# Twelve gather products instead of sixteen, with VectorE copies across rows for the turned half

## The chip, the cores and the metric

The kernel runs on one core of a Trainium2 chip. TensorE (PE) multiplies matrices, VectorE (DVE), ScalarE (ACT) and GpSimd (POOL) do the elementwise work, and SyncE (SP) issues the transfers. The metric is the device time of one execution in microseconds (us), lower is better.

## The reference, cut to what matters

256 tokens of 192 channels pass through a convolution-like attention layer, a causal attention layer, and then a mixture of eight experts, of which each token uses the two with the highest router scores:

```
logits = x @ router_W.T                 # 256 x 8
gate = softmax(logits); top 2 experts of each token
for e in range(8):                      # hidden widths 432 to 1584
    g, u = x @ gates[e].T, x @ ups[e].T
    out += w[:, e] * ((silu(g) * u) @ downs[e].T)
return x + out
```

## The kernel before, in words

Everything is written as explicit instruction streams for each engine, joined by semaphores; the order on an engine is the order in the code. The two attention layers come first. Then the router picks experts, and a dense expert stage takes up the last 40% of the time. Each expert works on the list of its tokens (up to 128 in the first pass).

Products on TensorE are done in fp16 halves: a value is held as an upper half and a lower half (the rest that the upper half left), and a product of two values takes three matmuls (upper x upper, lower x upper, upper x lower).

**The gather.** `zz` holds the normalised tokens as halves, 128 channels and then the last 64 (`REST`). `pick` is a 0/1 matrix for each expert that VectorE makes with sixteen comparisons (L684), four for each pair of expert group `g` and token block `t`, each four counted by the semaphore `pick`. The gather multiplies `zz` by `pick` (L997, 128x512 each): for each group of four experts and each of the two token blocks it makes four products into four PSUM banks: upper halves of the first 128 channels, upper|lower halves of the last 64 channels stacked on the 128 rows, lower halves of the first 128, and lower|upper halves of the last 64, which is the second one turned. The last 64 channels are wanted both ways round since gate weights lie on rows 0 to 63 and up weights on rows 64 to 127, and two half-height matmuls (L1036, L1038) run beside each other.

**From PSUM to SBUF.** ScalarE copies the banks of the first 128 channels into `zTe[:, z, 0]` (L457, semaphore `zTe_first`), VectorE those of the last 64 into `zTe[:, z, 1]` (L711, semaphore `zTe_second`). After the pair of the first group VectorE does the four small steps of `gates()` (L670 to L673), then the pair of the second group, then L717 and L718.

**The units.** The experts' hidden channels are worked through in 33 units of up to two chunks. `gate_up(u)` on TensorE makes the gate and up products (L1029 for the first channels, L1036 and L1038 for the last 64). It waits for both semaphores of group 0 at u=0 and of group 1 in expert 1, at u=2 (`gathered`). Behind it follow in turn: silu on ScalarE (L466), the product `hid` on VectorE (L727), its upper half on ScalarE (L450, `hid_upper`), its lower half on VectorE (L692, `hid_lower`). From u=3 on, `gate_up(u)` also waits for `hid_lower` of unit u-3, since three PSUM banks hold the up products in turn:

```python
if u >= 3 and n == 0:
    pe.wait_ge(sem("hid_lower"), u - 2)
```

**GpSimd at this place.** After the last `pick`, GpSimd makes the lower halves of the down weights unit by unit (`lower_down`, L301, a subtraction of two SBUF tensors), each released by a ScalarE cast (L439). The casts of units 0 and 1 are done early; that of unit 2 stands in ScalarE's queue behind the silu of unit 0.

A pass `n == 1` for lists of over 128 tokens is skipped with this data.

Of the kernel before, what the change touches and what calls it, by code (L numbers as in the profile page):

```python
# [19 lines left out]
F16 = mybir.dt.float16  # L20
# [6 lines left out]
P = 128  # L27
TOKENS = 256
SIDE = 16
DIM = 192  # L30
TC = TOKENS // P
# [35 lines left out]
PARTS = 3  # L67
DOWN_GROUPS = (0, 4, 6, 7)

GATHER_BANKS = ((0, 1, 2, 3), (4, 5, 6, 7))  # L70
REST = DIM - P

PLACED, SLOTW = 512, 448
# [30 lines left out]
def hybrid_kernel(nc, x, cst_d, wqkv0_d, rel_d, wproj0_d, wqkv1_d, wproj1_d, biases_d, router_d, gateup_d, down_d, out):  # L104
    with ExitStack() as ctx:
# [5 lines left out]
        def sem(name):  # L111
            if name not in sems:
                sems[name] = ctx.enter_context(nc.semaphore(name))
            return sems[name]
# [11 lines left out]
        def place(rows, *shape):  # L126

            n = int(np.prod(shape))
            got = early[0:rows, taken[0]:taken[0] + n]
            taken[0] += n  # L130
            assert taken[0] <= EARLY
            names = "abcd"[:len(shape)]
            return got.rearrange(f"p ({' '.join(names)}) -> p {' '.join(names)}", **dict(zip(names[1:], shape[1:])))
# [18 lines left out]
        sil = place(P, NH, 2, P)  # L152
        hid = place(P, NPROD, 2, P)

        zz = place(P, TC * (2 * P + 3 * REST) // 2).bitcast(F16).rearrange("p (t c) -> p t c", t=TC)
        rA = place(P, 3, TC, EXPERTS, EXPERTS)
        wrt = sb("wrt", [HALF, 2, EXPERTS])
        ones = sb("ones", [P, P])
# [45 lines left out]
        PS = ctx.enter_context(nc.psum_tensor("PS", [P, 8, 512], F32))  # L204
# [61 lines left out]
        @block.gpsimd  # L266
        def _(pool):
            g = nc.gpsimd
            g.memset(neg1[:], NEG).then_inc(sem("neg1_set"), 1)  # L269
            g.memset(ones[:], 1.0 / (TOKENS * GC)).then_inc(sem("ones_set"), 1)  # L270
            g.memset(negm[:], 0.0).then_inc(sem("negm_set"), 1)
            g.memset(V, 0.0).then_inc(sem("V_zero"), 1)
            pool.wait_ge(sem("V_zero"), 1)
            g.memset(V[:, :, :, HD:HD + 1], 1.0).then_inc(sem("V_set"), 1)
            pool.wait_ge(sem("cst_in"), 16)
            g.tensor_copy(identh[:], ident).then_inc(sem("identh_set"), 1)
            for t in range(TC):
                for at in (RHI, RLO):
                    g.tensor_copy(KS[:, t, :, at:at + 2 * SIDE],
                                  onehot[:, t, :].unsqueeze(1).broadcast_to([P, HEADS, 2 * SIDE])  # L280
                                  ).then_inc(sem("onehot_set"), 1)
            g.tensor_copy(identb[:], ident).then_inc(sem("identb_set"), 1)
            g.tensor_copy(sel[:], cst[:, C_ID:C_ID + HEADS].unsqueeze(2).broadcast_to([P, HEADS, P])
                          ).then_inc(sem("sel_set"), 1)
            g.tensor_copy(maskh[:, 0, :], cst[:, C_M:C_M + P]).then_inc(sem("mask_set"), 1)
            g.tensor_copy(maskh[:, 1, :], cst[:, C_MT:C_MT + P]).then_inc(sem("mask_set"), 1)
            g.tensor_copy(iotah[:], cst[:, C_IOTA:C_IOTA + P]).then_inc(sem("iota_set"), 1)

            def lower(p, m):

                e, c0, c1 = PIECES[p]
                pool.wait_ge(sem("upper"), PARTS * p + m + 1)
                g.tensor_tensor(wgateup[e][1][:, m, c0:c1], staged_piece(p)[:, m, :], wgateup[e][0][:, m, c0:c1], ALU.subtract  # L293
                                ).then_inc(sem("lower"), 1)

            def lower_down(u):

                e, j, nc_ = UNITS[u]
                w = CW[e]
                pool.wait_ge(sem("down_upper"), u + 1)  # L300
                g.tensor_tensor(wd_half[1][0:w, u % NDOWN, 0:nc_, :], wdown[e][:, j:j + nc_, :],  # L301
                                wd_half[0][0:w, u % NDOWN, 0:nc_, :], ALU.subtract).then_inc(sem("down_lower"), 1)

            pool.wait_ge(sem("L0_QT_ps"), NB)
            for at in (RHI, RLO):
                g.memset(QS[:, :, :, at:at + 2 * SIDE], 0.0).then_inc(sem("bias_zero"), 1)
            for p in range(4):
                for m in range(PARTS):
                    lower(p, m)
            lower(4, 0)  # L310

            pool.wait_ge(sem("L1_QS"), 2)
            for m in range(1, PARTS):
                lower(4, m)
            for p in (5, 6):
                for m in range(PARTS):
                    lower(p, m)

            pool.wait_ge(sem("zh"), 3)
            g.tensor_tensor(zz[:, :, P:2 * P], xn[:, :, 0:P], zz[:, :, 0:P], ALU.subtract).then_inc(sem("zl"), 1)  # L320
            g.tensor_tensor(zz[:, :, 2 * P + REST:2 * P + 2 * REST], xn[:, :, P:DIM], zz[:, :, 2 * P:2 * P + REST], ALU.subtract
                            ).then_inc(sem("zl"), 1)

            pool.wait_ge(sem("pick"), 2 * TC)
            for u in range(len(UNITS)):
                lower_down(u)
                if 3 <= u < 15 and u % 2:
                    lower(7 + (u - 3) // 6, (u - 3) // 2 % 3)
# [3 lines left out]
        def _(act):  # L332
# [89 lines left out]
            act.wait_ge(sem("L2_xT_ps"), 1)  # L422
            a.copy(xT[0:HALF, :, :], PS[0:HALF, 2, :].rearrange("p (c n) -> p c n", c=2)).then_inc(sem("L2_xT"), 1)
            act.wait_ge(sem("L2_xn"), TC)
            for c0, at in ((0, 0), (P, 2 * P), (P, 2 * P + 2 * REST)):
                n = P if c0 == 0 else REST
                a.copy(zz[:, :, at:at + n], xn[:, :, c0:c0 + n]).then_inc(sem("zh"), 1)
            act.wait_ge(sem("logit_shift"), 1)
# [57 lines left out]
        def _(dve):  # L486
# [188 lines left out]
            def expert_pass(n):  # L675
# [30 lines left out]
                    v.tensor_copy(placed[:, d % 2, :], bank16(4 + d % 2)[:, PLACED:PLACED + TOKENS]).then_inc(sem("yg"), 1)  # L706

                for g in range(2):
                    for z in range(2):
                        dve.wait_ge(sem("gather_ps"), 4 * n + 2 * g + z + 1)  # L710
                        v.tensor_copy(zTe[:, z, 1, g * 4:(g + 1) * 4, :],  # L711
                                      PS[:, GATHER_BANKS[g][2 * z + 1], :].rearrange("p (e s) -> p e s", e=4)
                                      ).then_inc(sem("zTe_second"), 1)
                    if n == 0 and g == 0:
                        gates()
                if n == 0:
# [45 lines left out]
        def _(pe):  # L762
# [221 lines left out]
            def expert_pass(n):  # L984
# [2 lines left out]
                    pe.wait_ge(sem("acc_done"), TC)  # L987
                for g in range(2):
                    if g == 0 and n == 0:
                        pe.wait_ge(sem("zh"), 3)  # L990
                        pe.wait_ge(sem("zl"), 2)
                    for t in range(TC):
                        pe.wait_ge(sem("pick"), 2 * TC * n + TC * g + t + 1)
                        for part in range(2):
                            first, rest = GATHER_BANKS[g][2 * part:2 * part + 2]
                            for bank, c0 in ((first, part * P), (rest, 2 * P + part * REST)):
                                ins = mm(PS[:, bank, :], zz[:, t, c0:c0 + P], pick[:, t, g * 4:(g + 1) * 4, :],  # L997
                                         start=(t == 0), stop=(t == TC - 1))
                            if t == TC - 1:
                                ins.then_inc(sem("gather_ps"), 1)  # L1000

                def gate_up(u):
# [156 lines left out]
```

## Time and profile before

| | us |
|---|---|
| median of 3 runs | 161.55 (161.26 to 162.07) |
| profiled execution, its own time | 162.63 |
| its span, first to last instruction | 160.8 |
| time outside the span | 1.83 |
| PE busy | 143.1 (89%) |
| VectorE busy | 83.7 (52%) |
| ScalarE busy | 91.4 (57%) |
| GpSimd busy | 81.5 (51%) |

The mean granted TensorE clock is 0.980 of full speed. The gather stands at 94.0 to 97.5 us of the span, the expert units behind it up to about 154. Shares of busy time are means over stages with different limits; what a change in one stage is worth is read in that stage, from the times of single instructions. Times are in us from the start of the span.

### The profile page before, as it was taken

To read this page: it belongs to the slowest core of one execution; us is meant where nothing else is said; L and a number is where in the kernel's file an instruction comes from. 1 tells how busy PE (TensorE), PEld (TensorE's weight loads), DVE (VectorE), ACT (ScalarE), POOL (GpSimd) and SP (SyncE) were. 2 spreads that over 40 slices of the span, in tenths; PEclk is the share of its full clock that TensorE was granted. 3 is DMA by queue.
4 is the path that set the end of the run, shared out by engine and by line. 5 is a ranking of instruction groups with operands and counts; after the bars stand their busy time and mean duration, and the time that the engine had idled before them with its cause. 6 is when DMAs were issued, how large, how long until landed. Compare 5 with 4: busy or idle time off the path is not lost.

```text
span 160.8 us, 4089 instructions
## 1 busy us (share of the span) xinstructions
PE 143.1 (89%) x1642; PEld 107.2 (67%) x1642; DVE 83.7 (52%) x228; ACT 91.4 (57%) x204; POOL 81.5 (51%) x83
## 2 busy tenths in 40 slices
PE   7899879877799899988897999999998999999940
PEld 3447665543456478666563548899998999999820
DVE  2540968652133245644128598557645755537450
ACT  3023899546726359558565386667665665566510
POOL 4930007937484009862754215899994654345300
PEclk9999999997899999999999999999999999999996
DMA  5999600299837900766301930000000000000001
GB/s 144 271 271 355 276 8 0 63 316 436 298 154 246 426 19 0 244 264 188 138 4 23 415 161 0 4 4 0 4 4 4 4 0 4 0 4 0 4 2 55
DMA packets 5959, 19.36 MB, mean 120 GB/s; under 512 B 465, under 2 KB 1841, under 8 KB 5426
## 3 DMA queue, kind: packets, MB, share of 16 engines
q1 hardware_dynamic: 5938, 19.08, 34.0%
q8 instruction: 14, 0.23, 0.6%
q14 instruction: 7, 0.06, 0.1%
HBM read 18.88 MB, written 0.20 MB: 119 GB/s over the span
## 4 chain that ended last, share of the span: by engine, by line
PE 69%; DVE 13%; ACT 6%; DMA 3%; issue 3%; POOL 3%; DVEq 0%; POOLq 0%; ACTq 0%
PE PS L1029 14%; PE PS L783 10%; PE PS L1075 8%; PE PS L1036 7%; ACT early L406 4%; PE PS L926 3%; PE PS L776 3%; PE PS L777 3%; DMA staged<-in_gateup 3%; PE PS L852 3%; PE PS L911 2%; DVE shared L576 2%; PE PS L997 2%; PE PS L770 2%; POOL wgu_sb L293 2%
## 5 line engine op out<-in xcount | busy, mean ns | idle before, releaser
L293 POOL TENSOR_TENSOR wgu_sb<-staged,wgu_sb 128x432 f16<-128x432 f32 (+6 forms) x21 | 35.3, 1700 | 24.7 <-ACT wgu_sb L339 15.9
L783 PE MATMUL PS<-neg 128*128 128x512 f16 x125 | 31.4, 391 | 1.2 <-POOL neg L269 1.0
L301 POOL TENSOR_TENSOR wdh<-wd_sb,wdh 120x384 f16<-120x384 f32 (+11 forms) x26 | 21.7, 846 | 17.2 <-ACT wdh L439 11.7
L692 DVE TENSOR_TENSOR sel<-PS,sel 122x256 f16<-122x256 f32 (+13 forms) x33 | 13.2, 399 | 20.9 <-ACT sel L450 20.9
L783 PEld LDWEIGHTS PS<-neg 128*128 128x128 f16 x125 | 12.0, 100 | 13.3 <-issue 1.7
L1029 PE MATMUL PS<-early,wgu_sb 128*120 128x128 f16 (+6 forms) x282 | 20.5, 222 | 0.0
L1075 PE MATMUL PS<-wdh,sel 122*128 122x192 f16 (+7 forms) x180 | 18.8, 245 | 0.8 <-DVE sel L692 0.7
L339 ACT CAST wgu_sb<-staged 128x432 f16<-128x432 f32 (+6 forms) x21 | 17.4, 874 | 3.3 <-DMA staged<-in_gateup 3.3
L439 ACT CAST wdh<-wd_sb 120x384 f16<-120x384 f32 (+11 forms) x26 | 12.4, 481 | 11.4 <-PE PS L1075 11.4
L1029 PEld LDWEIGHTS PS<-early,wgu_sb 128*120 128x120 f16 (+6 forms) x282 | 17.9, 128 | 1.2
L406 ACT ACTIVATE early<-PS 128x512 f32<-128x512 f32 (+1 forms) x24 | 12.3, 543 | 7.1 <-PE PS L914 7.1
L1075 PEld LDWEIGHTS PS<-wdh,sel 122*128 122x128 f16 (+7 forms) x180 | 14.3, 97 | 1.3 <-issue 1.1
L605 DVE TENSOR_REDUCE negm<-PS 128x4 bf16<-128x1024 f32 (+1 forms) x12 | 12.5, 1087 | 3.5 <-PE PS L884 2.2
L450 ACT CAST sel<-PS 122x256 f16<-122x256 f32 (+13 forms) x33 | 11.6, 351 | 4.3 <-DVE PS L727 3.1
L911 PE MATMUL PS<-shared 112*128 112x256 f16 (+1 forms) x48 | 12.2, 274 | 2.0 <-ACT early L406 1.6
L727 DVE TENSOR_TENSOR PS<-early,PS 122x256 f32<-122x256 f32 (+13 forms) x33 | 13.1, 398 | 0.4 <-ACT early L466 0.3
L466 ACT ACTIVATE early<-PS 122x256 f32<-122x256 f32 (+13 forms) x33 | 12.2, 370 | 0.8 <-PE PS L1038 0.8
L1036 PE MATMUL PS<-early,wgu_sb 64*120 64x128 f16 (+6 forms) x141 | 11.4, 221 | 0.6 <-DVE sel L692 0.5
L914 PE MATMUL PS<-negmT,sel 128*128 128x256 bf16 (+1 forms) x48 | 11.8, 269 | 0.0
L1038 PE MATMUL PS<-early,wgu_sb 64*120 64x128 f16 (+6 forms) x141 | 11.6, 222 | 0.0
L1036 PEld LDWEIGHTS PS<-early,wgu_sb 64*120 64x120 f16 (+6 forms) x141 | 9.1, 125 | 2.0 <-issue 0.8
L293 POOL TENSOR_TENSOR shared<-staged,shared 128x854 f16<-128x854 f32 (+1 forms) x6 | 10.0, 1663 | 0.0
(166 smaller groups left out, 256.2 us busy)
## 6 DMA issues: line engine op xcount, KB each, us to landing
staged<-in_gateup SPq DMA_DIRECT2D x1, 1980.0 KB, 7.6
wd_sb<-in_down SPq DMA_DIRECT2D x1, 1920.0 KB, 13.8
staged<-in_gateup SPq DMA_DIRECT2D x1, 1633.5 KB, 6.6
wd_sb<-in_down SPq DMA_DIRECT2D x1, 1536.0 KB, 10.2
staged<-in_gateup SPq DMA_DIRECT2D x1, 1344.0 KB, 6.6
staged<-in_gateup SPq DMA_DIRECT2D x1, 1281.0 KB, 5.8
shared<-in_down SPq DMA_DIRECT2D x1, 1248.0 KB, 7.9
staged<-in_gateup SPq DMA_DIRECT2D x1, 1134.0 KB, 7.1
```

The source lines that it names most:

```text
L293: g.tensor_tensor(wgateup[e][1][:, m, c0:c1], staged_piece(p)[:, m, :], wgateup[e][0][:, m, c0:c1], ALU.subtract).then_inc(sem("lower"), 1)
L301: g.tensor_tensor(wd_half[1][0:w, u % NDOWN, 0:nc_, :], wdown[e][:, j:j + nc_, :], wd_half[0][0:w, u % NDOWN, 0:nc_, :], ALU.subtract).the ...
L339: a.copy(wgateup[e][0][:, m, c0:c1], staged_piece(p)[:, m, :]).then_inc(sem("upper"), 1)
L406: a.activation(PT[:, h % BATCH, 0:n], PS[:, 4 + h % 2, 0:n], ACT.Exp).then_inc(sem(L + "PT"), 1)
L605: v.tensor_reduce(negm[:, t, cols], PS[:, 0:BATCH, t * TOKENS:t * TOKENS + keys], AX.X, ALU.max, negate=True).then_inc(sem(L + "negm"), 1)
L692: v.tensor_tensor(lower, PS[0:CW[e], UP_BANKS[u % 3], 0:nc_ * P], upper, ALU.subtract).then_inc(sem("hid_lower"), 1)
L727: v.tensor_tensor(up if n == 0 else hid[0:w, u % NPROD, 0:nc_, :].rearrange("p i n -> p (i n)"), sil[0:w, i % NH, 0:nc_, :].rearrange("p i ...
L783: mm(PS[:, bank, :], neg1[:], neg1[:].unsqueeze(1).broadcast_to([P, 4, P]), start=True, stop=True)
L911: mm(dst, KT[:, h, k * P:(k + 1) * P], QT[:, h, q0:], start=True, stop=False)
L1029: ins = mm(outs[c][m], weights[c][a][:, m], zTe[:, b, 0, e, :], start=(leads and a + b + c == 0), stop=not leads and b == 1, skip_group_ch ...
L1036: mm(outs[c][0], weights[c][a][0:REST, 2], zTe[0:REST, b, 1, e, :], start=(leads and a + b + c == 0), stop=not leads and b == 1, skip_grou ...
L1075: ins = mm(y, hid_half[a][0:w, u % NSPLIT, c, :], wd_half[b][0:w, u % NDOWN, c, :], start=first and a + b == 0, stop=last and a == 1)
```

## The change

TensorE no longer makes the turned product (lower|upper of the last 64 channels). Three products stand for each group and token block, and `gather_ps` is counted after the second and the third of the last block. `zz` no longer holds the third piece of the last 64 channels, so ScalarE's third cast there (L427) goes. VectorE still casts the one remaining bank of the last 64 channels (L711), waits for its own semaphore, and then makes the turned form with two copies inside SBUF: rows 64 to 127 to rows 0 to 63 (L714 of the changed kernel), and rows 0 to 63 to rows 64 to 127 (L715), 512 fp16 values in each row. The semaphore `zTe_second` is counted by the cast and by the second copy; TensorE's waits keep their counts.

```diff
-GATHER_BANKS = ((0, 1, 2, 3), (4, 5, 6, 7))
+GATHER_BANKS = ((0, 1, 2), (4, 5, 6))
...
-            for c0, at in ((0, 0), (P, 2 * P), (P, 2 * P + 2 * REST)):
+            for c0, at in ((0, 0), (P, 2 * P)):
                 n = P if c0 == 0 else REST
                 a.copy(zz[:, :, at:at + n], xn[:, :, c0:c0 + n]).then_inc(sem("zh"), 1)
...
                 for g in range(2):
-                    for z in range(2):
-                        dve.wait_ge(sem("gather_ps"), 4 * n + 2 * g + z + 1)
-                        v.tensor_copy(zTe[:, z, 1, g * 4:(g + 1) * 4, :],
-                                      PS[:, GATHER_BANKS[g][2 * z + 1], :].rearrange("p (e s) -> p e s", e=4)
-                                      ).then_inc(sem("zTe_second"), 1)
+                    dve.wait_ge(sem("gather_ps"), 4 * n + 2 * g + 1)
+                    group = slice(g * 4, (g + 1) * 4)
+                    v.tensor_copy(zTe[:, 0, 1, group, :], PS[:, GATHER_BANKS[g][1], :].rearrange("p (e s) -> p e s", e=4)
+                                  ).then_inc(sem("zTe_second"), 1)
+                    dve.wait_ge(sem("zTe_second"), 4 * n + 2 * g + 1)
+                    v.tensor_copy(zTe[0:REST, 1, 1, group, :], zTe[REST:, 0, 1, group, :])
+                    v.tensor_copy(zTe[REST:, 1, 1, group, :], zTe[0:REST, 0, 1, group, :]).then_inc(sem("zTe_second"), 1)
                     if n == 0 and g == 0:
                         gates()
...
                     for t in range(TC):
                         pe.wait_ge(sem("pick"), 2 * TC * n + TC * g + t + 1)
-                        for part in range(2):
-                            first, rest = GATHER_BANKS[g][2 * part:2 * part + 2]
-                            for bank, c0 in ((first, part * P), (rest, 2 * P + part * REST)):
-                                ins = mm(PS[:, bank, :], zz[:, t, c0:c0 + P], pick[:, t, g * 4:(g + 1) * 4, :],
-                                         start=(t == 0), stop=(t == TC - 1))
-                            if t == TC - 1:
+                        for part, (bank, c0) in enumerate(zip(GATHER_BANKS[g], (0, 2 * P, P))):
+                            ins = mm(PS[:, bank, :], zz[:, t, c0:c0 + P], pick[:, t, g * 4:(g + 1) * 4, :],
+                                     start=(t == 0), stop=(t == TC - 1))
+                            if t == TC - 1 and part >= 1:
                                 ins.then_inc(sem("gather_ps"), 1)
```

On TensorE, the stretch from the first gather product to the first matmul of `gate_up(0)` reads so before:

```order
L997 MATMUL PS<-early 128x512 [waits pick,zl,zh]
L997 MATMUL PS<-early 128x512 x3
L997 MATMUL PS<-early 128x512 [waits pick]
L997 MATMUL PS<-early 128x512 x3
L997 MATMUL PS<-early 128x512 [waits pick]
L997 MATMUL PS<-early 128x512 x3
L997 MATMUL PS<-early 128x512 [waits pick]
L997 MATMUL PS<-early 128x512 x3
L1029 MATMUL PS<-early,wgu_sb 108x128 [waits zTe_second,zTe_first,lower]
```

and so with the change:

```order
L997 MATMUL PS<-early 128x512 [waits pick,zl,zh]
L997 MATMUL PS<-early 128x512 x2
L997 MATMUL PS<-early 128x512 [waits pick]
L997 MATMUL PS<-early 128x512 x2
L997 MATMUL PS<-early 128x512 [waits pick]
L997 MATMUL PS<-early 128x512 x2
L997 MATMUL PS<-early 128x512 [waits pick]
L997 MATMUL PS<-early 128x512 x2
L1029 MATMUL PS<-early,wgu_sb 108x128 [waits zTe_second,zTe_first,lower]
```

Each block is shorter by one product; the waits stay where they were.

On VectorE, the stretch from the last comparisons to the product `hid` of unit 0 reads so before (the tile `early` holds `pick`, `zTe` and the silu results, `rg` and `rs` the router's numbers):

```order
L684 TENSOR_SCALAR early<-iotah,spot 128x128 x8
L711 CAST early<-PS 128x512 [waits gather_ps] x2
L670 TENSOR_REDUCE rs<-rg 128x2 [waits logit_exp]
L671 RECIPROCAL rs<-rs 128x2 [waits dve_chain]
L672 TENSOR_TENSOR rg<-rg,rs 128x16 [waits dve_chain]
L673 SCALAR_TENSOR_TENSOR wtop<-rg 128x16 [waits dve_chain]
L711 CAST early<-PS 128x512 [waits gather_ps,dve_chain]
L711 CAST early<-PS 128x512 [waits gather_ps]
L717 CAST early<-wtop 128x16
L718 TENSOR_TENSOR early<-wtop,early 128x16 [waits dve_chain]
L727 TENSOR_TENSOR PS<-early,PS 108x256 [waits silu]
```

and so with the change, from the first cast on (L719 and L720 are the L717 and L718 of before, and the product `hid` follows them as it did):

```order
L711 CAST early<-PS 128x512 [waits gather_ps]
L714 COPY early<-early 64x512 [waits zTe_second]
L715 COPY early<-early 64x512
L670 TENSOR_REDUCE rs<-rg 128x2 [waits logit_exp]
L671 RECIPROCAL rs<-rs 128x2 [waits dve_chain]
L672 TENSOR_TENSOR rg<-rg,rs 128x16 [waits dve_chain]
L673 SCALAR_TENSOR_TENSOR wtop<-rg 128x16 [waits dve_chain]
L711 CAST early<-PS 128x512 [waits gather_ps,dve_chain]
L714 COPY early<-early 64x512 [waits zTe_second]
L715 COPY early<-early 64x512
L719 CAST early<-wtop 128x16
L720 TENSOR_TENSOR early<-wtop,early 128x16 [waits dve_chain]
```

In each group one cast from PSUM gives way to two copies inside SBUF, the first of which waits for the cast; `gates()` stands behind the first group's copies.

## Rows read from the trace of the kernel before

**Rows 1.** Chain that ended last, at the gather: start, us, engine, line, count.
```profile
94.16 3.45 PE PS L997 x16
```

**Rows 2.** PE timeline, units 0, 2, 3: start, us, engine, line, op, tiles, shapes.
```profile
97.45 0.22 PE L1029 MATMUL PS<-early,wgu_sb 128*108 128x128 f16 x1
...
100.76 0.22 PE L1036 MATMUL PS<-early,wgu_sb 64*106 64x128 f16 x1
...
100.82 0.22 PE L1036 MATMUL PS<-early,wgu_sb 64*106 64x128 f16 x1
...
100.99 0.23 PE L1036 MATMUL PS<-early,wgu_sb 64*106 64x128 f16 x1
```

**Rows 3.** DVE timeline from the last comparisons to the lower half of unit 0.
```profile
95.50 0.41 DVE L684 TENSOR_SCALAR early<-iotah,spot 128x128 f16<-128x128 f16 x2
...
95.83 0.68 DVE L711 CAST early<-PS 128x512 f16<-128x512 f32 x1
...
95.83 1.28 DVE L711 CAST early<-PS 128x512 f16<-128x512 f32 x2
97.03 0.16 DVE L670 TENSOR_REDUCE rs<-rg 128x2 f32<-128x16 f32 x1
97.22 0.17 DVE L671 RECIPROCAL rs<-rs 128x2 f32<-128x2 f32 x1
97.42 0.40 DVE L672 TENSOR_TENSOR rg<-rg,rs 128x16 f32<-128x16 f32 x1
...
98.06 1.29 DVE L711 CAST early<-PS 128x512 f16<-128x512 f32 x2
...
99.56 0.42 DVE L727 TENSOR_TENSOR PS<-early,PS 108x256 f32<-108x256 f32 x1
100.42 0.42 DVE L692 TENSOR_TENSOR sel<-PS,sel 108x256 f16<-108x256 f32 x1 [0.44 <-ACT sel L450]
```

**Rows 4.** ACT timeline: casts of the first group's channels, silu of unit 0.
```profile
95.50 1.07 ACT L457 CAST early<-PS 128x512 f16<-128x512 f32 x2 [0.54 <-PE PS L997]
...
98.80 0.39 ACT L466 ACTIVATE early<-PS 108x256 f32<-108x256 f32 x1 [0.50 <-PE PS L1038]
```

**Rows 5.** DVE timeline, the copy inside SBUF in the second attention layer.
```profile
59.96 0.25 DVE L560 COPY shared<-shared 128x384 f16<-128x384 f16 x1
```

**Rows 6.** POOL timeline at the gather: the subtractions of units 0, 1 and 2.
```profile
95.99 0.92 POOL L301 TENSOR_TENSOR wdh<-wd_sb,wdh 108x384 f16<-108x384 f32 x1 [5.03 <-DVE early L684]
...
95.99 1.79 POOL L301 TENSOR_TENSOR wdh<-wd_sb,wdh 108x384 f16<-108x384 f32 x2 [5.03 <-DVE early L684]
...
99.66 0.92 POOL L301 TENSOR_TENSOR wdh<-wd_sb,wdh 106x384 f16<-106x384 f32 x1 [1.88 <-ACT wdh L439]
```

**Rows 7.** DVE and POOL timelines, L506 in layer 1 and in layer 2.
```profile
51.97 0.17 DVE L506 TENSOR_SCALAR lrt<-lmv 128x2 f32<-128x2 f32 x1
...
83.70 2.69 POOL L293 TENSOR_TENSOR wgu_sb<-staged,wgu_sb 128x1320 f16<-128x1320 f32 x1 [1.97 <-ACT wgu_sb L339]
...
85.62 0.80 DVE L506 TENSOR_SCALAR lrt<-lmv 128x2 f32<-128x2 f32 x1
```

**Rows 8.** POOL and DVE timelines in the router, two subtractions and three tensor products.
```profile
89.81 0.68 POOL L320 TENSOR_TENSOR early<-xn,early 128x256 f16<-128x256 f32 x1 [3.41 <-ACT early L427]
90.44 0.53 POOL L321 TENSOR_TENSOR early<-xn,early 128x128 f16<-128x128 f32 x1
...
90.38 0.29 DVE L646 TENSOR_TENSOR early<-rg 128x128 f32<-128x128 f32 x1
90.59 0.52 DVE L647 TENSOR_TENSOR early<-rg 128x128 f32<-128x128 f32 x1
91.15 0.29 DVE L649 TENSOR_TENSOR early<-early,cst 128x128 f32<-128x128 f32 x1
```

**Rows 9.** Windows: stretch, us, busy PE, PEld, DVE, ACT, POOL, PEclk, DMA; PE timeline.
```profile
34.90:38.30 3.40, 1.67 (x14) 0.96 (x12) 2.24 (x3) 3.18 (x7) 2.54 (x2) 1.00 1.06 411
38.36:41.77 3.41, 3.41 (x24) 1.59 (x24) 0.42 (x1) 1.85 (x3) 2.33 (x2) 0.50 0.88 359
...
21.04 0.63 PE L852 MATMUL PS<-identh,shared 128*112 128x128 f16 x8 [1.35 <-DVE shared L551]
```

More of the change, by code:

```diff
@@ L153, in hybrid_kernel @@
         hid = place(P, NPROD, 2, P)
-        zz = place(P, TC * (2 * P + 3 * REST) // 2).bitcast(F16).rearrange("p (t c) -> p t c", t=TC)
+        zz = place(P, TC * 2 * DIM // 2).bitcast(F16).rearrange("p (t c) -> p t c", t=TC)
         rA = place(P, 3, TC, EXPERTS, EXPERTS)
@@ L317, in _ @@
                     lower(p, m)
-            pool.wait_ge(sem("zh"), 3)
+            pool.wait_ge(sem("zh"), 2)
             g.tensor_tensor(zz[:, :, P:2 * P], xn[:, :, 0:P], zz[:, :, 0:P], ALU.subtract).then_inc(sem("zl"), 1)
@@ L989, in expert_pass @@
                     if g == 0 and n == 0:
-                        pe.wait_ge(sem("zh"), 3)
+                        pe.wait_ge(sem("zh"), 2)
                         pe.wait_ge(sem("zl"), 2)
```

## The prediction, on record before the run

> **What bounds the kernel now.** I read the chain that ended last first: around the gather and behind it, it is TensorE almost without a break, with all sixteen gather products on it in 3.45 us [rows 1], 0.216 us each. That invites the sum 4 x 0.216 = 0.86 us saved. So I went through the timelines of the engines that TensorE waits for, to see how far TensorE could move forward. At 97.45 the array passes from the last gather product to unit 0 without a gap [rows 2]; the second VectorE cast, which ends at 95.83 + 1.28 = 97.11 [rows 3], was ready 0.34 earlier, and ScalarE's casts end at 95.50 + 1.07 = 96.57 [rows 4]. At 100.99 it is different. The matmuls of unit 2 start every 0.06, the last at 100.82, so the array could have gone on at 100.88; unit 3 starts at 100.99 [rows 2], 0.15 after the lower half of unit 0 (L692) ended at 100.42 + 0.42 = 100.84 [rows 3]. Unit 3 waits for it. Hence a second chain runs close beside TensorE: VectorE's casts, `gates()`, casts, L727, then L450 on ScalarE, L692, unit 3. TensorE is only 0.11 behind it. A gain of TensorE alone is given back at unit 3; a loss on VectorE comes out in full.
>
> **TensorE's part of the change.** Twelve products take 2.59. Starting at 94.00 (3.45 before 97.45), they leave the array at about 96.6. The last `pick` comparison ends at 95.50 + 0.41 = 95.91 [rows 3] and the tenth product, which needs it, is due at 94.00 + 9 x 0.216 = 95.94, so a wait of at most 0.1 arises there. But unit 0 needs `zTe_second`. VectorE can't begin its first cast before the comparisons end, as now, so the 0.86 is cut at once to what VectorE allows: were the pair of casts replaced at equal length, unit 0 could start 0.15 (the step seen at unit 3) after 97.11, at 97.26, a gain of 0.19 that unit 3 mostly takes back.
>
> ScalarE's dropped cast and GpSimd's subtraction behind it I cost at nothing: `zl` is ready at 90.44 + 0.53 = 90.97 [rows 8], three us before the gather; even with that cover gone it would be a gain, not a price.
>
> **VectorE's part, the copies alone.** Now the first group takes 97.03 - 95.83 = 1.20 from its first cast to L670, and the next instruction starts 0.08 before the casts end [rows 3]. Then there would be one cast of 0.68, a step of 0.03 for the wait (L670 ends at 97.19, L671 starts at 97.22), and two copies. No copy from one half of the rows to the other is in the trace. The nearest is L560, 384 fp16 values in SBUF to SBUF, 0.25 [rows 5]; for 512 that is 0.25 (if the time were all fixed) to 0.33 (if all by size). The far bound is the cast's 0.68 for 512 values, if crossing rows takes away whatever makes L560 fast. I take 0.28, as L560 has the same type and memories: 0.68 + 0.03 + 0.56 - 0.08 = 1.19 against 1.20. So the copies alone change nothing on VectorE, twice.
>
> **The copies beside GpSimd.** The first copy would start at 95.83 + 0.68 + 0.03 = 96.54. GpSimd then runs two subtractions back to back, 95.99 to 96.91 and 96.86 to 97.78 [rows 6], released by the last `pick`, which doesn't move. The trace shows what such company does to VectorE. L506, 0.17 alone, took 0.80 beside a GpSimd subtraction and ended at 86.42, 0.03 after it (86.39) [rows 7]. L672 took 0.40 and ended at 97.82, 0.04 after 97.78 [rows 3, 6]. L647, of the same shape as L649, took 0.52 instead of 0.29 and ended at 91.11, 0.14 after L321 [rows 8]. Against this, RECIPROCAL L671 took 0.17 in the midst of a subtraction, and the cast L711 from PSUM took 0.68 beside one [rows 3, 6]. So some VectorE instructions inside SBUF stand still until GpSimd's instruction is over, and others don't. No row has a COPY in this company. L560 moves 384 values in 0.25 where the cast, which isn't held, takes 0.68 for 512; it must use a faster way than the cast, and that way may be what GpSimd shares. So I take COPY as held, like L506, which also works on one tensor in SBUF; the other bound is not held, at +0.
>
> The Trainium skill (SBUF — State Buffer, section Who interferes with whom) says that `copy`, `cast` and `tensor_scalar` in VectorE's two-port modes share a port pair with GpSimd, and whichever is issued first holds it for its whole instruction. The trace agrees for TENSOR_SCALAR (0.80 for 0.17) and has no COPY beside GpSimd. By that rule the sum is the held one below; by L671's row it would be no change.
>
> Held, step by step. The first copy asks at 96.54 and gets its turn at 96.91. What is left of it then lies between 0.03 and 0.28; I take 0.16, near L647's 0.14: end 97.07. Who is next? Rows 8 show the same meeting: L646 began before L321 and ran its full 0.29 between L320 and L321, then L647 right behind it had to wait for L321. The turns alternated. So GpSimd's second subtraction goes next and ends at 97.78 + 0.16 = 97.94, and the second copy ends 0.16 later, at 98.10. L670 starts at 98.02 instead of 97.03, +0.99. L672 now finds GpSimd idle: 0.17 in place of 0.40, -0.23. The second group's cast starts +0.76. Its copies fall at about 99.5 to 100.1. GpSimd's third subtraction, now at 99.66 [rows 6], is released by the cast behind the silu of unit 0 (98.80 [rows 4]), and that moves with unit 0 to about 100.4, so this pair isn't held and adds 0. L727 and L692 come 0.76 later.
>
> TensorE: unit 0 starts at 98.10 + 0.15 = 98.25, +0.80; without another wait unit 3 could go at 100.88 + 0.80 = 101.68, while L692 allows it at 100.99 + 0.76 = 101.75. So unit 3 is 0.76 late. Behind it everything is fed by TensorE, GpSimd's and ScalarE's halves too, and TensorE is nearly always busy; the delay reaches the end. Sum: 162.63 + 0.76 = 163.39 for the profiled execution. That one lies 1.08 above the median of the runs, so against the runs: 161.55 + 0.76 = **162.3**.
>
> **The rivals.**
> - *Both copies before the second subtraction.* If VectorE keeps its turn, the second copy ends at about 97.3; GpSimd's second subtraction moves to 97.3 to 98.2 and holds L672 until then, 0.4 later than now. L727 comes about 0.45 late: 162.0. For it speaks that the copies stand back to back; against it L646 and L647, which did too.
> - *No holding up* (not slower). As for L671. Unit 0 starts up to 0.19 earlier, L692 stays, unit 3 gains at most 0.11: 161.4 to 161.6. If the copies follow each other at L684's step of 0.41 - 0.25 = 0.16, it gains some 0.1 more in the second group. It decides at one point: whether the first copy ends before 96.91.
> - *One value at a time*, 0.68 a copy, on a path that GpSimd doesn't share. First group 0.68 + 0.03 + 1.36 - 0.08 = 1.99 (+0.79), L672 free again (-0.23), second group +0.79: +1.35, 162.9. Against it L560.
> - *The clock falls.* In the forecast the array idles from 96.6 to 98.25. After 34.90 to 38.30, with the array busy 1.67 of 3.40, the granted clock was 0.50 (1.2 GHz) for 3.41; an idle time of 1.35 before 21.04 cost nothing [rows 9]. Half of 3.41 lost is 1.7: 164.0.
> - *The 0.86 comes through:* 160.7. It would need L692 to come 0.75 earlier, for which no row speaks.
>
> **How the numbers follow.** Forecast 0.52 (a GpSimd that keeps both turns, +0.9, counted in it), both copies first 0.13, no holding up 0.18, one value at a time 0.08, clock 0.06, all of it gained 0.03. A measurement of this kernel tells about 0.5%, 0.81 us, from no change. The forecast's 0.76 lies just under that edge, so half of it counts as slower: slower 0.26 + 0.08 + 0.06 = 0.40, faster 0.03, within 0.57. The range reaches from no holding up to one value at a time, 161.3 to 163.0; the forecast's own is 162.0 to 162.6, from 0.03 and 0.28 in place of the 0.16 and the runs' own spread.
>
> **What would show it.** Right: twelve products end near 96.6; L714 lasts some 0.5 and ends just behind GpSimd's first subtraction; L715 ends just behind the second; L672 falls to 0.17; unit 0 starts near 98.2, unit 3 near 101.7; the second group's copies take 0.25 to 0.3. Wrong: short copies in the first group, a second subtraction that starts late (both first), or copies of 0.6 in the second group. The prediction falls if COPY isn't held, or if unit 3 turns out not to wait for L692.

## The result and the profile after

The changed kernel takes 164.97 us (164.53 to 166.0, 4 runs) against 161.42 before; the ratio is 1.0211 with an interval of 1.0168 to 1.0254. It is 3.5 us slower, over four times the 0.76 of the forecast and outside its range.

The two profiled executions hide this. Their spans differ by only 1.1 us:

```profile
span 161.9 us, 4082 instructions
...
PEclk9999999999999999999999999999999999999995
```

The second row is the granted clock in 40 slices, in tenths of full speed. The profiled execution of before fell to half clock for 3.41 us in the first layer [rows 9]; this one didn't, and it reaches the gather at 93.01 instead of 94.00. Times are therefore best compared from the first gather product on. On VectorE (start, us, engine, line, tiles, shapes; L719, L720 and L729 are the L717, L718 and L727 of before):

```profile
94.83 0.68 DVE L711 CAST early<-PS 128x512 f16<-128x512 f32 x1
95.55 0.51 DVE L714 COPY early<-early 64x512 f16<-64x512 f16 x1
96.07 0.90 DVE L715 COPY early<-early 64x512 f16<-64x512 f16 x1
97.01 0.17 DVE L670 TENSOR_REDUCE rs<-rg 128x2 f32<-128x16 f32 x1
...
97.41 0.17 DVE L672 TENSOR_TENSOR rg<-rg,rs 128x16 f32<-128x16 f32 x1
...
97.83 0.69 DVE L711 CAST early<-PS 128x512 f16<-128x512 f32 x1
98.55 0.29 DVE L714 COPY early<-early 64x512 f16<-64x512 f16 x1
98.85 0.29 DVE L715 COPY early<-early 64x512 f16<-64x512 f16 x1
99.17 0.17 DVE L719 CAST early<-wtop 128x16 f16<-128x16 f32 x1
99.38 0.90 DVE L720 TENSOR_TENSOR early<-wtop,early 128x16 f16<-128x16 f32 x1
100.21 0.41 DVE L729 TENSOR_TENSOR PS<-early,PS 108x256 f32<-108x256 f32 x1
101.06 0.42 DVE L692 TENSOR_TENSOR sel<-PS,sel 108x256 f16<-108x256 f32 x1 [0.44 <-ACT sel L450]
```

These answer to [rows 3]. On GpSimd at the same place, in the columns of [rows 6]:

```profile
95.00 0.91 POOL L301 TENSOR_TENSOR wdh<-wd_sb,wdh 108x384 f16<-108x384 f32 x1 [5.32 <-DVE early L684]
...
95.00 1.83 POOL L301 TENSOR_TENSOR wdh<-wd_sb,wdh 108x384 f16<-108x384 f32 x2 [5.32 <-DVE early L684]
...
99.34 0.91 POOL L301 TENSOR_TENSOR wdh<-wd_sb,wdh 106x384 f16<-106x384 f32 x1 [2.51 <-ACT wdh L439]
```

Three subtractions end at 95.91, 96.83 and 100.25, and each has a VectorE instruction that ends just behind it: L714 at 96.06, L715 at 96.97, L720 at 100.28. The copies of the second group, with GpSimd idle, take 0.29 each; L719, with GpSimd idle, 0.17. In the kernel before, the two steps on the weights were through before the third subtraction started (99.66 [rows 6]):

```profile
99.27 0.17 DVE L717 CAST early<-wtop 128x16 f16<-128x16 f32 x1
99.46 0.17 DVE L718 TENSOR_TENSOR early<-wtop,early 128x16 f16<-128x16 f32 x1
```

On TensorE, the last gather products, the first matmul of unit 0 and the first of unit 3 [rows 2]:

```profile
95.20 0.60 PE L997 MATMUL PS<-early 128*128 128x512 f16 x2
97.12 0.29 PE L1029 MATMUL PS<-early,wgu_sb 128*108 128x128 f16 x2 [1.32 <-DVE early L715]
...
101.63 0.23 PE L1036 MATMUL PS<-early,wgu_sb 64*106 64x128 f16 x1 [0.91 <-DVE sel L692]
```

From the first gather product, unit 0 comes 4.11 us later (3.45 before), unit 3 8.62 (6.99 before): 0.66 and 1.63 are lost. The silu of unit 1 (L466) is 7.91 behind that product against 6.28, that of the last unit 60.33 against 58.72; the loss stays at 1.6 from unit 3 to the last unit. Behind the last silu 8.56 us pass to the end of the span, 8.08 before; that part is scatter, as it runs from 7.91 to 8.96 over the profiled executions of all kernels here, whether near 1.8 or near 3 us lie outside the span. So the spans differ by -0.99 (ahead of the gather), 1.61 and 0.48.

So 1.6 of about 3.5 us lie at the gather. The rest is in no engine's rows. Time minus span is 2.85, 3.48, 3.70 and 3.43 us in the four runs of the changed kernel; the profiled execution of before had 1.83.

### The profile page after: what moved, and what is told of

Same layout as the page of the kernel before. It is cut to its first block, busy times and chain, and to the rows that moved or that the text cites. A ratio compares the mean times of both kernels' runs of the same rounds, so it can differ in the third digit from the quotient of the medians.

```text
span 161.9 us, 4082 instructions
## 1 busy us (share of the span) xinstructions
PE 142.0 (88%) x1638; PEld 106.6 (66%) x1638; DVE 84.8 (52%) x230; ACT 90.9 (56%) x203; POOL 81.3 (50%) x83
## 4 chain that ended last, share of the span: by engine, by line
PE 64%; DVE 17%; ACT 6%; DMA 3%; issue 3%; POOL 3%; DVEq 0%; POOLq 0%; ACTq 0%
PE PS L1029 12%; PE PS L785 10%; PE PS L1075 8%; PE PS L1036 6%; ACT early L406 4%; PE PS L778 3%; DMA staged<-in_gateup 3%; PE PS L779 3%; PE PS L854 3%; PE PS L928 3%; PE PS L913 2%; DVE shared L576 2%; PE PS L772 2%; POOL wgu_sb L293 2%; PE PS L1085 2%
## 5 line engine op out<-in xcount | busy, mean ns | idle before, releaser
L785 PE MATMUL PS<-neg 128*128 128x512 f16 x125 | 32.2, 400 | 1.2 <-POOL neg L269 1.0
L692 DVE TENSOR_TENSOR sel<-PS,sel 122x256 f16<-122x256 f32 (+13 forms) x33 | 13.1, 397 | 20.9 <-ACT sel L450 20.9
L466 ACT ACTIVATE early<-PS 122x256 f32<-122x256 f32 (+13 forms) x33 | 12.2, 370 | 2.1 <-PE PS L1038 2.1
L913 PE MATMUL PS<-shared 112*128 112x256 f16 (+1 forms) x48 | 11.5, 262 | 2.1 <-ACT early L406 1.7
L729 DVE TENSOR_TENSOR PS<-early,PS 122x256 f32<-122x256 f32 (+13 forms) x33 | 13.1, 397 | 0.4 <-ACT early L466 0.3
L916 PE MATMUL PS<-negmT,sel 128*128 128x256 bf16 (+1 forms) x48 | 11.1, 259 | 0.0
```

The source lines that it names most:

```text
L692: v.tensor_tensor(lower, PS[0:CW[e], UP_BANKS[u % 3], 0:nc_ * P], upper, ALU.subtract).then_inc(sem("hid_lower"), 1)
L729: v.tensor_tensor(up if n == 0 else hid[0:w, u % NPROD, 0:nc_, :].rearrange("p i n -> p (i n)"), sil[0:w, i % NH, 0:nc_, :].rearrange("p i ...
L785: mm(PS[:, bank, :], neg1[:], neg1[:].unsqueeze(1).broadcast_to([P, 4, P]), start=True, stop=True)
L913: mm(dst, KT[:, h, k * P:(k + 1) * P], QT[:, h, q0:], start=True, stop=False)
```

## The experiments

The theory for the gather is that copies and two-input steps inside SBUF stand still beside GpSimd; for the rest two theories were on the table, chance or something that the change does to the program outside the span. All times below are medians; "outside" is time minus span, lowest to highest run. "Before" are all other runs of the kernel before on the same chip, with medians of 161.56, 161.75, 161.68 and 161.81 in the four series; the ratios are taken from the runs and need not be the quotients of the medians. TensorE's instructions are counted in the program, a product with its weight load as one. In the one table:

| kernel | us | ratio to before, interval | outside | TensorE's instructions |
|---|---|---|---|---|
| control, before | 161.80 | 1.0016 (0.9993 to 1.0040) | 1.75 to 1.84 | 2598 |
| control, changed | 164.62 | 1.0210 (1.0170 to 1.0251) | 2.90 to 3.43 | 2590 |
| GpSimd later | 164.20 | 1.0157 (1.0116 to 1.0198) | 2.87 to 3.47 | 2590 |
| weights later | 163.85 | 1.0167 (1.0123 to 1.0210) | 3.12 to 3.44 | 2590 |
| before, VectorE longer | 161.64 | 0.9984 (0.9953 to 1.0016) | 1.77 to 1.83 | 2598 |
| changed, TensorE and ScalarE as before | 164.10 | 1.0144 (1.0078 to 1.0209) | 1.76 to 1.81 | 2598 |
| changed, VectorE as before | 164.64 | 1.0177 (1.0126 to 1.0227) | 2.94 to 3.43 | 2590 |
| GpSimd later, VectorE as before | 162.76 | 1.0057 (1.0026 to 1.0089) | 2.87 to 3.48 | 2590 |
| before, TensorE 8 shorter | 163.35 | 1.0080 (1.0044 to 1.0116) | 3.15 to 3.46 | 2590 |
| before, TensorE 8 longer | 161.60 | 1.0000 (0.9967 to 1.0033) | 1.77 to 1.82 | 2606 |
| GpSimd later, TensorE as before | 161.84 | 1.0005 (0.9977 to 1.0032) | 1.74 to 1.84 | 2598 |
| the same, weights later too | 161.45 | 0.9982 (0.9956 to 1.0008) | 1.74 to 1.84 | 2598 |
| before, TensorE 120 longer | 163.16 | 1.0113 (1.0004 to 1.0221) | 2.95 to 3.72 | 2718 |
| before, TensorE 128 longer | 161.83 | 1.0005 (0.9964 to 1.0045) | 1.77 to 1.84 | 2726 |

**The two controls**, without an edit.

> The kernel before, unchanged, as a control. The changed kernel lost 3.5 us (164.97 against 161.42), but from its first gather product (93.01) to the silu of unit 1 (101.42) only 1.63 us more than before passed (from 94.00 to 100.78), and from there on both kernels run in step (33 silus, the difference stays within 0.01). Theory A (the rest is no work of the change): this control shows the same spread of what lies ahead of the gather, behind the last unit and outside the span, so single runs differ by 1 us and more among themselves. Theory B (something outside the gather also got longer with the change): all runs here have 1.8 us outside the span, against 2.85 to 3.7 in the changed kernel's four runs.

> The changed kernel, unchanged, beside the control on one chip. Theory A: 1.6 us slower than the control where the granted clocks and the ends are alike, so a ratio near 1.010. Theory B: again 3 us and more slower, a ratio near 1.02, with over a microsecond of it outside the span.

The spread of the control is all in the span (159.3 to 160.7); outside it has 1.75 to 1.84 in twelve runs. The changed kernel again has 2.9 to 3.4. Theory A, chance, falls. The medians of the outside times differ by 3.27 - 1.78 = 1.49, and 1.49 + 1.63 = 3.12 accounts for 164.62 - 161.56 = 3.06. The loss at the gather repeats: in the four profiled executions of the changed program (the first one, this control, and the two below in which only the skipped pass differs) the last silu comes 60.33 to 60.35 behind the first gather product, in seven of the program before 58.69 to 58.72.

**GpSimd's subtractions behind the copies and the weights' step.**

```diff
-            pool.wait_ge(sem("pick"), 2 * TC)
+            pool.wait_ge(sem("weights_split"), 1)
             for u in range(len(UNITS)):
```

> The changed kernel with one wait moved: GpSimd starts its subtractions for the down weights only after VectorE's last step ahead of the units (the weights' lower half), so that none of the copies, nor that step, meets a GpSimd instruction. Theory 1 (the copies and the weights' step stand still until GpSimd is through): both copies of the first group take 0.29 like those of the second, the weights' step 0.17 instead of 0.90, unit 0 starts 0.9 us earlier against the first gather product than in the changed kernel, the silu of unit 1 1.6 earlier, the time is within 0.3 us of the control. Theory 2 (copies across rows are slow by themselves the first time, or wait for something else): the copies still take 0.5 and 0.9, and the time stays 1 us or more above the control. GpSimd's halves come later, at about 99 to 102 us, when the first down product waits for them at 102.4; if that is too late, unit 0's down product waits.

VectorE's rows of this run, the first group's copies, `gates()` and the weights' step, and TensorE's, unit 0 and unit 3 (the first gather product starts at 94.90):

```profile
97.44 0.29 DVE L714 COPY early<-early 64x512 f16<-64x512 f16 x1
97.74 0.29 DVE L715 COPY early<-early 64x512 f16<-64x512 f16 x1
...
98.46 0.17 DVE L672 TENSOR_TENSOR rg<-rg,rs 128x16 f32<-128x16 f32 x1
...
100.44 0.17 DVE L720 TENSOR_TENSOR early<-wtop,early 128x16 f16<-128x16 f32 x1
```

```profile
98.17 0.34 PE L1029 MATMUL PS<-early,wgu_sb 128*108 128x128 f16 x3 [0.49 <-ACT early L457]
...
101.96 0.23 PE L1036 MATMUL PS<-early,wgu_sb 64*106 64x128 f16 x1 [0.19 <-DVE sel L692]
```

Theory 1 holds for the stage: 0.29, 0.29 and 0.17, unit 0 at +3.27 and the last silu at +58.79 (58.72 before), so the 1.6 us are gone. The row puts unit 0's wait down to a ScalarE cast, but L715 ended at 98.03, 0.14 before, the step seen in the changed kernel (96.97 to 97.12). Theory 2 falls.

The time was missed: 164.20 instead of 161.9. Of that, 1.5 are the time outside, 2.87 to 3.47 as in the changed kernel. The rest lies in the spans, which run from 159.3 to 161.6; where in them is shown only for the profiled one, which comes to the gather at 94.90 (92.84 in the control of the changed kernel). The time alone doesn't tell this version from the changed kernel, as their intervals overlap. The rows do, and so do two pairs in the table in which GpSimd's start alone differs: with VectorE's length as before 1.0177 and 1.0057, with TensorE's 1.0144 and 1.0005, each pair with intervals apart.

Unit 3 comes at +7.06 against 6.99. So twelve products don't gain anything even with the copies free, since unit 3 still waits for L692, and VectorE is not quicker: its L692 ends 0.07 later than before, with 0.13 lost at each pair of copies and some 0.2 given back by L672, which no longer meets GpSimd (0.17 instead of 0.40).

**The weights' step alone moved behind the product of unit 0.**

```diff
-                if n == 0:
-                    link(v.tensor_copy(whalf[:, 0], wtop[:]))
-                    v.tensor_tensor(whalf[:, 1], wtop[:], whalf[:, 0], ALU.subtract).then_inc(sem("weights_split"), 1)
...
                                     ).then_inc(sem("hid"), 1)
+                    if n == 0 and u == 0:
+                        link(v.tensor_copy(whalf[:, 0], wtop[:]))
+                        v.tensor_tensor(whalf[:, 1], wtop[:], whalf[:, 0], ALU.subtract).then_inc(sem("weights_split"), 1)
```

> The changed kernel with VectorE's two steps on the weights moved from ahead of the product of unit 0 to behind it, nothing else. It tells the two losses apart: the copies still meet GpSimd's first two subtractions (0.5 and 0.9, unit 0 as late as in the changed kernel), while the weights' step that met the third one no longer stands ahead of unit 0's product. Theory 1: the silu of unit 1 comes 0.7 to 0.85 us earlier against the first gather product than in the changed kernel, and the time falls by as much. Theory 2 (unit 3 waits for something else): no change.

Unit 0 is at +4.11, as in the changed kernel; the silu of unit 1 comes 1.14 earlier (+6.77), but the last one only 0.65 (59.68). The time falls by 0.8, as forecast, though the intervals of the two kernels overlap; the silu of unit 1 gained more than the forecast 0.7 to 0.85. The moved cast met the same subtraction, in VectorE's and GpSimd's rows:

```profile
99.16 0.77 DVE L730 CAST early<-wtop 128x16 f16<-128x16 f32 x1
```

```profile
98.99 0.91 POOL L301 TENSOR_TENSOR wdh<-wd_sb,wdh 106x384 f16<-106x384 f32 x1 [2.51 <-ACT wdh L439]
```

It now delays L692, which stands behind it. So beside TENSOR_SCALAR, TENSOR_TENSOR [rows 7, 8] and COPY, a CAST inside SBUF is held too: 16 values, 0.77 instead of 0.17.

**The lengths of the programs.** The second pass is jumped over with this data, so what is added or left out there changes only how long an engine's program is. VectorE's was 386 instructions before and 390 after, TensorE's 2598 and 2590, ScalarE's 370 and 369. My first guess was VectorE. In the kernel before:

```diff
                 if n:
                     dve.wait_ge(sem("scatter"), EXPERTS)
                     dve.wait_ge(sem("beyond"), 1)
+                    for _ in range(4):
+                        v.tensor_copy(rs[:, 1, :], rs[:, 2, :])
```

> The kernel before with four small copies added to VectorE's program in the second pass, which is skipped with this data, so that no run executes them; VectorE's program gets as long as in the changed kernel (390 instructions instead of 386). In the control each of 12 runs has 1.7 to 1.8 us outside the span; the changed kernel and the two experiments built on it have 2.85 to 3.7. Theory L-DVE (the length of VectorE's program, in which the second pass is jumped over, sets that): 2.9 to 3.7 outside the span here, and the time 1.3 to 1.8 above the control with nothing executed in addition. Theory L-PE (TensorE's, shortened by 8 instructions, or ScalarE's by one): 1.8 outside, same time as before.

In the changed kernel, TensorE and ScalarE in the skipped pass (`keep_warm(7, 9)` makes nine products; a wait that was an instruction of its own goes into the first of them, so the count rises by eight):

```diff
                 if n == 1:
                     pe.wait_ge(sem("acc_done"), TC)
+                    keep_warm(7, 9)
...
             def expert_pass(n):
+                if n:
+                    a.copy(lrt[:, 1, :], lrs[:])
```

> The changed kernel with instructions added to TensorE's and ScalarE's programs in the skipped second pass, so that both are as long as in the kernel before (2598 and 370), VectorE's stays at 390. Nothing executed changes. Theory L-DVE: 2.85 to 3.7 us outside the span as in the changed kernel, ratio 1.02. Theory L-PE or ScalarE: 1.8 outside the span, ratio 1.01.

In the changed kernel, and in the version with GpSimd later, VectorE's copies for the first pass only (`if n == 0:` ahead of L714, L715 and their wait; the number that TensorE waits for in the skipped pass is lowered to match):

> The changed kernel with the four copies left out of the skipped second pass, so that VectorE's program is 386 instructions long as before; what is executed is the changed kernel. Theory L-DVE: 1.8 us outside the span, the time 1.6 above before (the loss at the gather alone, from the first product to the silu of unit 1 7.9 us against 6.28), ratio near 1.010. Theory L-PE or ScalarE: ratio 1.02, 3 us outside.

> Both causes taken away: GpSimd's subtractions start behind VectorE's steps on the weights, and VectorE's program has 386 instructions (the four copies left out of the skipped second pass). If GpSimd at the gather and the length of VectorE's program are the whole loss, this is within 0.3 us of before: unit 0 starts 3.27 us after the first gather product (3.45 before), the silu of unit 1 6.35 (6.28 before), 1.8 us outside the span. If anything else is lost, the ratio stays above 1.005.

The guess falls at all four: a longer VectorE program costs nothing, a shorter one mends nothing (2.94 to 3.43 outside), and with TensorE's and ScalarE's lengths put back the outside time is 1.76 to 1.81 at once. The time of that version, 164.10 over four runs, fell by only 0.5 where 1.5 are gone outside, as its spans, 161.9 to 163.0, are longer than the control's (161.0 to 162.2); its interval takes in the forecast 1.01, and its last silu is at +60.35 as in the changed kernel. The last of these kernels is 1.0 us above before, where within 0.3 was forecast, and 1.3 too long outside.

TensorE alone, in the kernel before: eight gather products fewer in the skipped pass, and a count higher by eight (`keep_warm(7, 9)` as above).

```diff
-                            for bank, c0 in ((first, part * P), (rest, 2 * P + part * REST)):
+                            for bank, c0 in ((first, part * P), (rest, 2 * P + part * REST))[0:2 - n]:
```

> The kernel before with eight gather products left out of the second pass on TensorE, which is skipped with this data, so nothing executed changes; TensorE's program has 2590 instructions as in the changed kernel instead of 2598, ScalarE's and VectorE's are as before. Theory L-PE: 2.9 to 3.5 us outside the span instead of 1.8, the time 1.1 to 1.6 above before. Theory L-ACT (it is ScalarE's one instruction less, which was put back together with TensorE's in the second of the length experiments): 1.8 outside, time as before.

> The kernel before with eight products more on TensorE in the skipped second pass (2606 instructions). If what counts is where in the program its end falls, and not that it is shorter, this may go either way: 1.8 us outside if the end stays on the same side of whatever border lies between 2590 and 2598, some other value if there is another border within eight instructions on this side.

Eight products that are never executed, left out, cost 1.4 to 1.6 us outside the span (3.15 to 3.46); eight more cost nothing. TensorE's program alone is enough for the loss outside, and ScalarE's instruction less isn't needed for it.

**Both causes taken away, and a try at a better version.** The kernel with GpSimd later, with the two lengths put back; then also with the weights' step moved as above.

> The changed kernel with GpSimd's subtractions behind VectorE's steps on the weights, and TensorE's and ScalarE's programs as long as before (additions in the skipped second pass). The version with VectorE's program mended instead had 162.76, of which 2.9 to 3.5 were outside the span. If the two causes are GpSimd at the gather and the length of TensorE's (or ScalarE's) program, this one has 1.8 outside and lies within 0.5 us of before, near 161.3; if a loss is left, above 162.

> As the run before it, and VectorE's two steps on the weights moved behind the product of unit 0, so that this product no longer waits for them (they fill VectorE's wait for ScalarE there), and GpSimd starts behind them. A try at beating both kernels: unit 0 starts 3.27 us after the first gather product (3.45 before), the silu of unit 1 near 6.1 (6.28 before), so 0.2 to 0.3 us below before, 161.2 to 161.4. Rival: unit 0's down product waits for the weights or for GpSimd's halves, which then come 0.5 later, and the gain is gone.

With both causes gone nothing that can be measured is left of the loss: 1.0005, with an interval of 0.9977 to 1.0032. The second one has VectorE's product of unit 0 right behind the copies, the weights in the wait for ScalarE:

```profile
97.73 0.29 DVE L717 COPY early<-early 64x512 f16<-64x512 f16 x1
97.94 0.41 DVE L728 TENSOR_TENSOR PS<-early,PS 108x256 f32<-108x256 f32 x1
98.39 0.17 DVE L732 CAST early<-wtop 128x16 f16<-128x16 f32 x1
98.60 0.17 DVE L733 TENSOR_TENSOR early<-wtop,early 128x16 f16<-128x16 f32 x1
98.80 0.43 DVE L694 TENSOR_TENSOR sel<-PS,sel 108x256 f16<-108x256 f32 x1
```

Its last silu is at +58.40 against 58.72, and its ratio 0.9982 with an interval up to 1.0008: the 0.3 us in the stage can be seen in the rows, but not told from no change in the time.

**Where TensorE's program ends.** Open was whether a shorter program is slow as such. The kernel before got `keep_warm(7, 121)` and `keep_warm(7, 129)` in the skipped pass, the edit above with larger numbers, which raise the count by 120 and 128.

> The kernel before with 120 products added on TensorE in the skipped second pass: 2718 instructions, that is the changed kernel's 2590 and 128 more. Nothing executed changes. Theory L-block (what counts is where the end of TensorE's program falls in blocks of a fixed size, and 128 products with their 128 weight loads fill a whole number of blocks): outside the span as with 2590, 2.9 to 3.5 us. Theory L-short (a program below some length between 2590 and 2598 is slow, any longer one is not): 1.8 us. The Trainium skill (Runtime: NRT & Kernel Launch, section Instruction fetch mechanics) says that code is fetched in blocks of 256 instructions; by that page the first theory holds.

> As the run before it with 128 products added: 2726 instructions, the 2598 of before and 128 more. Theory L-block: 1.8 us outside the span, as with 2598. Theory L-short: 1.8 us. If both this and the run with 2718 instructions show 3 us, the length of the jump decides and not where the end falls.

2718 instructions have 2.95 to 3.72 outside, like 2590; 2726 have 1.77 to 1.84, like 2598 and 2606. Neither an end with some 3 us outside nor one with 1.8 changes when the count rises by 128. So neither a shorter program as such costs the time nor a longer jump: it is where the end falls, in some recurring grid. With a weight load for each product (the executed part has 1642 of either) the 129 products, less the wait, are 257 instructions, and an end of either kind lies some 16 from one of the other. The Trainium skill (Runtime: NRT & Kernel Launch, section Instruction fetch mechanics) says that an engine's code is fetched in blocks of 256 instructions, and that a jump out of the fetched part forces a load before execution goes on. The recurrence agrees with the page's 256 but doesn't single it out, as blocks of 128 or 64 would fit these five ends too. Whether the end of the program counts or the place behind the skipped pass to which the jump goes is not told apart, since both move together. What TensorE does after the span is in no trace here; that it fetches one block more is not shown.

## Why the prediction was wrong, step by step

*The two chains.* Right. TensorE was stopped at unit 3 by L692, with a gap of 0.91 in the rows above; where the copies were free, it still was, by 0.19.

*TensorE's part.* Right. Twelve products left the array 2.79 after the first started (95.20 + 0.60 = 95.80), and unit 0 waited for the second copy. The forecast 2.59 counts them from start to start; the 2.79 has the end of the last one in it.

*The copies alone.* Right for a copy, 0.29 against 0.28, but not for the pair. The sum took off 0.08, since the next instruction starts that much before a cast from PSUM ends. Behind a pair of copies L670 and L719 start 0.03 to 0.04 after the end (97.01 after 96.97, 99.17 after 99.14). So the second group takes 99.17 - 97.83 = 1.34 up to the weights' step, where it took 99.27 - 98.06 = 1.21: each pair costs VectorE 0.13 and not 0.

*The copies beside GpSimd.* Right in its mechanism and near in size. The turns alternated as with L646 and L647 [rows 8]: L714 ended 0.15 behind the first subtraction, L715 0.14 behind the second, L672 fell to 0.17. Unit 0 was 0.66 late where 0.80 was forecast: the second subtraction ended 3.82 behind the first gather product, 0.04 later than before, and not the 0.16 that the first copy's turn was to cost it. That the second group's cast came 0.76 late, just as forecast, is in part luck: these 0.12 too many and the 0.12 too few behind the pair of copies cancel. The rule from the Trainium skill (SBUF — State Buffer, section Who interferes with whom) that I weighed there held for COPY (0.51 and 0.90 against 0.29) and for CAST (0.77 against 0.17) too.

*"So this pair isn't held and adds 0. L727 and L692 come 0.76 later."* Here the first step failed. The copies of the second group were indeed not held, and the third subtraction moved as forecast with ScalarE's cast. But the pair added its 0.13, and I stopped looking at the copies. Behind them stands L718 (L720 after), a step with two inputs in SBUF, the shape that I had just seen held at L672 [rows 3]. Before, it started at 99.46 and was through when the third subtraction began at 99.66 [rows 6]; now it started 0.04 behind that subtraction and waited for all of it, 0.90 instead of 0.17. On VectorE 0.76 + 0.13 + 0.73 make 1.62; unit 3 came 1.63 late instead of 0.76. Moving it away (weights later) took 0.65 off the last silu, moving GpSimd 1.54 of the 1.61.

*"Sum: 162.63 + 0.76."* The second step. The sum took the 1.83 outside the span as fixed, without a reason. It grew by 1.5 since the four products fewer in each of the two passes moved the end of TensorE's program; I had counted what is executed and not where the code ends. Nothing in the trace of before could have told that; the runs with a changed length show it.

*The rivals.* The clock stayed up: no half clock followed the 1.32 of idle time. Both copies in one go, no holding up, and one value at a time didn't occur. With only the first error mended, 161.55 + 1.63 = 163.2 would still have been 1.8 short, 0.2 above the range.

## What to carry to other kernels

When an instruction is put on an engine that shares something with another, list every instruction behind it up to the next wait of the bounding chain, and ask for each whether its new place meets the neighbour, not only for the one that was added. Time saved on the engine that looks like the bound is worth what the second chain leaves, here at most 0.11 us of 0.86. When a time moves by more than the spans do, compare time minus span over all runs, and change the length of a program in code that isn't executed before looking for a cause in the work.

## What the runs showed of the hardware that I had not expected

- Eight matmuls fewer in TensorE's skipped code lengthen the time outside the span by 1.4 to 1.6 us, and eight more do nothing; with the count higher by 128 either outcome comes back. Over all kernels here the outside time is 1.74 to 1.84 or 2.85 to 3.72, never between. Four instructions on VectorE move nothing.
- A VectorE CAST of 16 values in each row waited 0.6 us for GpSimd (0.77 instead of 0.17): the size of the instruction didn't protect it.
- A copy of 64 rows to the other 64 took 0.29 for 512 fp16 values, no more than L560's time by size within rows (0.25 for 384 [rows 5], by size 0.33 for 512). But L670 and L719 behind such a pair started 0.03 to 0.04 after its end, where L670 and L717 start 0.08 before the end of a cast from PSUM; the product of unit 0, put there, again started 0.08 before the end (97.94 against 98.02).
